# The opening of a vision-transformer tower re-ordered: a finer projection, an earlier first transpose, another order of loads

**Trace summary.** The page is one execution under the profiler, slowest core; times in us unless marked ns, Lnnn a source line. Parts: engine busy times, 40 slices in busy tenths (PEclk is TensorE's granted clock), DMA queues, the critical chain, the costliest instruction groups (busy, mean ns, idle before and its releaser), DMA issues.

```text
span 661.9 us, 11504 instructions
## 1 busy us (share of the span) xinstructions
PE 442.3 (67%) x3713; PEld 399.1 (60%) x3713; DVE 320.6 (48%) x1080; ACT 209.4 (32%) x481; POOL 202.8 (31%) x183
## 2 busy tenths in 40 slices
PE   6698232213621238999998960899997734999991
PEld 5644132211521227999887950899996533988991
DVE  1737899986668772232222223366552852222321
ACT  0036464652000003445343420324333001443440
POOL 0136334210100084443444323443431103233311
PEclk9889555555555557999999895787985755998996
DMA  8400000000300334886777323000000046798460
GB/s 288 97 0 1 0 1 1 0 1 1 110 0 0 64 95 123 220 205 183 191 191 182 75 55 67 1 1 2 2 1 1 24 130 182 198 286 227 127 195 18
DMA packets 34848, 58.78 MB, mean 89 GB/s; under 512 B 11502, under 2 KB 25886, under 8 KB 34558
## 3 DMA queue, kind: packets, MB, share of 16 engines
q1 hardware_dynamic: 27918, 48.03, 25.3%
q0 software_dynamic: 6896, 10.31, 7.4%
HBM read 50.38 MB, written 7.94 MB: 88 GB/s over the span
## 4 chain that ended last, share of the span: by engine, by line
PE 31%; DMA 25%; DVE 25%; issue 8%; SPq 4%; POOL 3%; ACT 3%; POOLq 0%; DVEq 0%; ACTq 0%
DMA y_rows<-OB,sidx 17%; PE psum L657 6%; PE psum L716 5%; PE psum L513 3%; PE psum L668 3%; DMA out_h<-OB,sidx 3%; DVE R L1236 2%; PE psum L470 2%; PE psum L766 2%; PE psum L485 2%; DMA B<-in_f_b 2%; PE psum L591 2%; POOL R L416 2%; DMA pw<-in_a_pw 2%; DVE stats L1035 1%
## 5 line engine op out<-in xcount | busy, mean ns | idle before, releaser
L657 PE MATMUL psum<-XTG,W 96*128 96x128 f32 x1032 | 128.8, 283 | 7.3 <-DMA B<-in_f_b 6.2
L657 PEld LDWEIGHTS psum<-XTG,W 96*128 96x128 f32 x1032 | 123.5, 198 | 11.2 <-DMA B<-in_f_b 9.2
L894 ACT ACTIVATE R<-psum,B 128x128 f32<-128x128 f32 x258 | 75.9, 365 | 113.7 <-PE psum L657 113.7
L668 PE MATMUL psum<-W,R 128*128 128x192 f32 x516 | 93.2, 332 | 2.3 <-ACT R L894 2.3
L668 PEld LDWEIGHTS psum<-W,R 128*128 128x128 f32 x516 | 85.1, 194 | 2.9 <-ACT R L894 2.6
L351 POOL TENSOR_TENSOR R<-R,hmask 96x888 bf16<-96x888 bf16 (+1 forms) x32 | 58.5, 1848 | 39.8 <-ACT R L913 28.5
L405 POOL DMA_INDIRECT y_rows<-OB,sidx x26 | 41.2, 1585 | 79.6 <-DMA y_rows<-OB,sidx 73.4
L894 ACT ACT_TABLE_LOAD x21 | 26.9, 1283 | 97.5 <-PEq L684 70.8
L1375 DVE TENSOR_TENSOR OB<-psum,B 128x192 f32<-128x192 f32 x43 | 15.4, 358 | 86.8 <-PE psum L668 86.0
L391 POOL DMA_INDIRECT R<-x_rows,gidx x43 | 42.2, 982 | 47.3 <-issue 36.5
L1372 DVE SCALAR_TENSOR_TENSOR gsc<-R,EOV 128x8 f32 (+1 forms) x43 | 7.1, 166 | 74.8 <-POOLq L403 74.6
(11 more groups left out here) (219 smaller groups left out, 704.7 us busy)
## 6 DMA issues: line engine op xcount, KB each, us to landing
W<-in_f_w SPq DMA_DIRECT2D x58, 576.0 KB, 4.0
B<-in_f_b SPq DMA_DIRECT2D x28, 96.0 KB, 4.4
R<-in_patches SPq DMA_DIRECT2D x2, 1152.0 KB, 8.5
x_rows<-XN SPq DMA_DIRECT2D x2, 864.0 KB, 4.3
aw<-in_a_w SPq DMA_DIRECT2D x2, 432.0 KB, 10.5
y_rows<-H SPq DMA_DIRECT2D x1, 864.0 KB, 6.0
x_rows<-H SPq DMA_DIRECT2D x1, 864.0 KB, 6.1
R<-in_patches SPq DMA_DIRECT2D x1, 768.0 KB, 4.9
```

The lines of the kernel that those rows point to most:

```text
L657: last = pe.matmul(PS[:, 2 + 2 * j + f // 3, 128 * (f % 3):128 * (f % 3 + 1)], W1[j][:, k, 128 * f:128 * (f + 1)], XTG[j][:, k, :], start= ...
L668: last = pe.matmul(PS[:, 6 + j, 0:D], HT[j][:, f, :], W2[j][:, f, :], start=(f == 0), stop=(f == FT - 1))
L894: act.activation(HT[j][:, f, :], PS[:, 2 + 2 * j + f // 3, 128 * (f % 3):128 * (f % 3 + 1)], func, bias=B1[j][:, f:f + 1], scale=1.0).then ...
```

**Old kernel.**

| | before |
|---|---|
| median of 3 runs | 662.93 us (659.70 to 665.38) |
| span of the profiled execution | 661.9 us |
| granted TensorE clock, mean of the span | 0.762 |
| VectorE busy, 0 to 14 us | 1.80 us |
| VectorE busy, 14 to 32 us | 11.62 us |
| VectorE busy, 32 to 52 us | 7.12 us |
| VectorE busy, 52 to 84 us | 27.56 us |
| VectorE busy, 84 to 156 us (rounds 2 to 7 of the softmax) | 63.50 us |

**Task.**

```python
h = patches @ W_proj.T + b_proj            # 32 images, 36 patches each, 768 -> 192
h = concatenate([cls, h], axis=1)          # 37 tokens an image, 1184 in all
# attention 0, quantised (fq = round to int8 steps)
q, k, v = fq(fq(layernorm(h)) ...)         # x @ fq(qkv_w).T + qkv_b, 192 -> 576, 12 heads
p = int_softmax(fq(q @ k.T * 0.25))        # integer exponential, then powers of two of round(sum/exp)
h = h + fq(fq(p @ v) @ fq(proj_w).T + proj_b)
h = h + moe_expert_choice(layernorm(h))    # 8 experts
h = h + causal_attention(layernorm(h))
h = h + moe_argmax(layernorm(h))           # 8 experts
```

**Patch.** The projection's pieces become 4, 8, 8, 8 and 4 images, 30 units in place of 18, and VectorE's cast of a piece is split in three. TensorE multiplies patch tiles 0 to 6, transposes the first group, and then multiplies tiles 7 and 8. VectorE works out the scales before the first group's rows are scaled, and the weights after them. The weights `a0_w` and `a0_pw` are loaded between patch tiles; the biases, constants and class token are loaded by ScalarE's queue. Some waits on the small loads move to later stages.

```diff
-IMG_CHUNKS = [(0, 12), (12, 12), (24, 8)]
+IMG_CHUNKS = [(0, 4), (4, 8), (12, 8), (20, 8), (28, 4)]
+CHUNK_OF = [0, 1, 1, 2, 2, 3, 3, 4]
+EMBED_BANK = [2, 3, 4, 5, 6, 0, 1, 3, 6]
+EVACS = [2, 2, 3, 3, 4]
...
-        EMBED_LOADS = [(0, 1), (1, 3), (3, 6), (6, 9)]
+        EMBED_LOADS = [(0, 1), (1, 2), (2, 4), (4, 6), (6, 9)]
...
-                if k == 0:
-                    sp.dma_start(vrow["b_patch"][:], row(t["b_patch"])).then_inc(s["ld_bias"], 16)
...
-            sp.dma_start(aw[0][:], t["a0_w"]).then_inc(s["ld_aw"], 16)
-            sp.dma_start(pw[0][:], t["a0_pw"]).then_inc(s["ld_aw"], 16)
+                if k == 2:
+                    sp.dma_start(aw[0][:], t["a0_w"]).then_inc(s["ld_aw"], 16)
+                    sp.dma_start(pw[0][:], t["a0_pw"]).then_inc(s["ld_aw"], 16)
...
-                pool.wait_ge(l["k_ready"], 2 * (BC * c // 12) + 1)
+                pool.wait_ge(l["k_ready"], 3 * CHUNK_OF[c] + 1)
...
+                    if n == 7:
+                        pe.wait_ge(s["embed_acc"], 5)
...
+            pe.wait_ge(s["ld_patch"], 16)
+            embed(0, 7)
             transposes(0, 0)
-            transposes(0, 1)
+            embed(7, 9)
             l = L[0]
             pe.wait_ge(s["wq_ready"], 1)
             qkv(0)
-            transposes(0, 2)
...
-            qkv(1, range(3))
+            transposes(0, 1)
             scores(0, l, QBD0[0], QKB_K, 0)
-            qkv(1, range(3, 6))
+            transposes(0, 2)
+            qkv(1)
             scores(1, l, QBD0[1], QKB_K, 2)
+            qkv(2)
             pe.wait_ge(l["n_ready"], 1)
             scores(2, l, QBD0[0], QKB_K, 0)
-            qkv(2)
-
-            pe.wait_ge(l["k_ready"], 6)
+            qkv(3)
+            qkv(4)
+
+            pe.wait_ge(l["k_ready"], 15)
...
             take_qkv(0, 6)
+            evacuate(0, (1,))
+            evac_scores(0)
             evacuate(0, (2,))
             take_qkv(6, 9)
-            evac_scores(0)
-            take_qkv(9, 11)
             quotients(0)
-            take_qkv(11, 12)
+            take_qkv(9, 12)
             evac_scores(1)
-            evac_scores(2)
             take_qkv(12, 15)
             ratio_parts(0)
+            take_qkv(15, 18)
+            evac_scores(2)
             quotients(1)
-            take_qkv(15, 18)
+            take_qkv(18, 24)
             ratio_parts(1)
+            take_qkv(24, 30)
             quotients(2)
...
-            layernorm(0, scales_and_weights)
+            stats_of(0, 0)
+            scales()
+            scale_rows(0, 0)
+            weights()
+            stats_of(0, 1)
+            scale_rows(0, 1)
+            evacuate(0, 0)
+            stats_of(0, 2)
+            scale_rows(0, 2)
...
-                for m0, m1 in ((0, 4), (4, 6)):
+                for m0, m1 in ((0, 2), (2, 4), (4, 6)):
...
             spread_qkv(0)
+            evacuate(0, 1)
+            evacuate(0, 2)
             differences(0)
             alternate(exponentials(0))
             spread_qkv(1)
...
                 if c == 0:
                     spread_qkv(2)
+                    spread_qkv(3)
+                    spread_qkv(4)
                     value_rows()
```

More of the change, by code:

```diff
@@ L219, in row @@
             return ap.partition_broadcast(128)
-        NSMALL = 10
-        EMBED_LOADS = [(0, 1), (1, 3), (3, 6), (6, 9)]
+        NSMALL = 8
+        EMBED_LOADS = [(0, 1), (1, 2), (2, 4), (4, 6), (6, 9)]
         (B157, B62, R_WQ, R_A1, R_AT, R_A2, R_PW, R_A3, AL_QKV, AL_S, AL_C, AL_P, X0, X30, NRQ, BQ, BI, CI, FL0, FL1, FL2,
@@ L233, in _ @@
                 sp.dma_start(patches[:, n0:n1, :, :], t["patches"][:, n0:n1, :, :]).then_inc(s[f"ld_patch{k}"], 16)
-                if k == 0:
-                    sp.dma_start(vrow["b_patch"][:], row(t["b_patch"])).then_inc(s["ld_bias"], 16)
[L236 to L241, removed]
-            sp.dma_start(aw[0][:], t["a0_w"]).then_inc(s["ld_aw"], 16)
-            sp.dma_start(pw[0][:], t["a0_pw"]).then_inc(s["ld_aw"], 16)
-            small = [(vrow[k][:], row(t[k])) for k in ("a0_pb", "a1_pb")]
+                if k == 2:
+                    sp.dma_start(aw[0][:], t["a0_w"]).then_inc(s["ld_aw"], 16)
+                    sp.dma_start(pw[0][:], t["a0_pw"]).then_inc(s["ld_aw"], 16)
+            small = [(vrow["a1_pb"][:], row(t["a1_pb"]))]
             small += [(gate_w[0][:], t["f0_gw"]), (gate_w[1][:], t["f1_gw"]), (gate_b[:], row(t["f1_gb"])),
-                      (bqk[0][:], t["a0_bqkv"]), (bqk[1][:], t["a1_bqkv"]), (rel[:, 1:N], t["rel"]),
+                      (bqk[1][:], t["a1_bqkv"]), (rel[:, 1:N], t["rel"]),
                       (aw[1][:], t["a1_w"]), (pw[1][:], t["a1_pw"])]
@@ L444, in _, with embed @@
         def _(pe):
-            pe.wait_ge(s["ld_patch"], 16)
-            for k, (n0, n1) in enumerate(EMBED_LOADS):
-                pe.wait_ge(s[f"ld_patch{k}"], 16)
+            def embed(n0, n1):
                 for n in range(n0, n1):
-                    if n >= 8:
-                        pe.wait_ge(s["embed_acc"], n - 7)
+                    for k, (first, _) in enumerate(EMBED_LOADS):
+                        if n == first:
+                            pe.wait_ge(s[f"ld_patch{k}"], 16)
+                    if n == 7:
+                        pe.wait_ge(s["embed_acc"], 5)
                     for k in range(KP):
-                        last = pe.matmul(PS[:, n % 8, 0:D], patches[:, n, k, :], w_patch[:, k, :],
+                        last = pe.matmul(PS[:, EMBED_BANK[n], 0:D], patches[:, n, k, :], w_patch[:, k, :],
                                          start=(k == 0), stop=(k == KP - 1))
@@ L460, in transposes @@
                     pe.wait_ge(s["ld_const"], 96)
-                    pe.wait_ge(s["embed_acc"], 8)
+                    pe.wait_ge(s["embed_acc"], 4)
+                if n == 0 and g == 1:
+                    pe.wait_ge(s["embed_acc"], 9)
                 if g == 2:
@@ L476, in qkv @@
                 b0, nb = IMG_CHUNKS[g]
-                pe.wait_ge(LN[0]["evac_a"], 4 if g else 2)
-                pe.wait_ge(LN[0]["evac_d"], 4 if g else 2)
+                pe.wait_ge(LN[0]["evac_a"], EVACS[g])
+                pe.wait_ge(LN[0]["evac_d"], EVACS[g])
+                if g == 0:
+                    pe.wait_ge(s["embed_acc"], 7)
+                if g == 1:
+                    pe.wait_ge(LN[0]["evac_a"], 4)
+                    pe.wait_ge(LN[0]["evac_d"], 4)
                 for m in ms:
                     u = 6 * g + m
-                    if u >= 2:
+                    if u >= 2 and u not in (6, 7):
                         pe.wait_ge(l["qk_evac"], u - 1)
@@ L501, in scores @@
                     pe.wait_ge(l["qk_evac"], 6)
+                if c == 1 and l is L[0]:
+                    pe.wait_ge(LN[0]["evac_a"], 3)
+                    pe.wait_ge(LN[0]["evac_d"], 3)
                 if l is L[0]:
-                    pe.wait_ge(l["k_ready"], 2 * (BC * c // 12) + 2)
+                    pe.wait_ge(l["k_ready"], 3 * CHUNK_OF[c] + 2)
                 for i in range(ST):
@@ L584, in router_logits @@
                 pe.wait_ge(l["proj_acc"], NT)
+                if a == 0:
+                    pe.wait_ge(s["ld_small"], 16 * NSMALL)
                 for g in range(3):
@@ L800, in evacuate @@
                     evacuate_group(copy, n, g, 0, LN[n]["evac_a"])
-            evacuate(0, (0, 1))
+            act.dma_start(vrow["b_patch"][:], row(t["b_patch"])).then_inc(s["ld_bias"], 16)
+            act.dma_start(sc[:], row(t["scales"])).then_inc(s["ld_scale"], 16)
+            act.wait_ge(s["mem_ready"], 1)
+            act.dma_start(H[0:B, NT - 1, :], t["cls"].partition_broadcast(B)).then_inc(s["ld_h"], 16)
+            for dst, src in ((ident[:], t["ident"]), (hmask[:], t["head_mask"]), (pmask[:], t["pair_mask"]), (imask[:], t["image_mask"]),
+                             (causal[:], t["causal"]), (erank[:], row(t["expert_rank"]))):
+                act.dma_start(dst, src).then_inc(s["ld_const"], 16)
+            act.dma_start(bqk[0][:], t["a0_bqkv"]).then_inc(s["ld_aw"], 16)
+            act.dma_start(vrow["a0_pb"][:], row(t["a0_pb"])).then_inc(s["ld_aw"], 16)
+            evacuate(0, (0,))
             l = L[0]
             act.wait_ge(s["cst_ready"], 1)
-            act.wait_ge(s["ld_small"], 16 * NSMALL)
             def take_qkv(u0, u1):
@@ L969, in col, with scales @@
                 return cst[0:n, i:i + 1]
-            def scales_and_weights():
+            def scales():
                 dve.wait_ge(s["ld_scale"], 16)
@@ L999, in scales_and_weights, with weights @@
                 then(dve.tensor_scalar(col(BQ), col(NRQ), -0.5, -0.5, ALU.mult, ALU.add))
-                dve.wait_ge(s["ld_aw"], 32)
-                dve.wait_ge(s["ld_small"], 16 * NSMALL)
+            def weights():
+                dve.wait_ge(s["ld_aw"], 64)
                 step(dve.tensor_scalar(awi[:], aw[0][:], col(R_WQ, CK), None, ALU.mult))
@@ L1020, in stats_of @@
```

(12 more changed lines are left out.)

**After the run.** Slower: a run takes 1.9% more time than it did.

| | before | changed |
|---|---|---|
| median of 4 runs | 664.15 us | 674.20 us (669.95 to 679.08) |
| ratio, with its 95% interval | | 1.0188 (1.0136 to 1.0241) |
| span of the profiled execution | 661.9 us | 677.2 us |
| first softmax reduction starts | 52.63 us | 46.93 us |
| second softmax reduction starts | 63.12 us | 62.45 us |

A forecast was written before the change was run, and what follows sets the result against it. VectorE was taken to bound the rounds from 84 us on; a first reduction 14 us earlier, mostly given back, left last casts near 76.5 against 80.15 us, about 3.5 us gained, perhaps 5: 658.5 us, between 653.5 and 662.5 us.

The forecast's parts named there:

- From 84 us on the rounds are bound by VectorE, so the change is worth what it moves the start of round 2: Rounds from round 2 on: run as before, bound by VectorE; the gain is what moves round 2's start, 84.49 us before.
- The weights are there in time, and the first softmax reduction starts near 39 us: Opening: VectorE no longer waits for projection weights until 24.65 us; first softmax reduction near 39 us, 14 us earlier than 52.63.
- that sum: Opening: seven tiles end near 21 us, first projection near 31, short units about 4, head mask 3.85, first reduction near 39.
- Most of it is given back: the second reduction starts near 53 us, the second quotients near 62 us, the third reduction ends near 72 us: Opening's softmax: second chunk's cast behind first softmax near 47 us; second reduction near 53 us, against 63.12 us before.
- Three casts of 20 images take about 5 us behind the third reduction and end near 76.5 us; the value path stays: Opening's end on VectorE: three last casts with last units about 5 us, ending near 76.5 us against 80.15; value path unchanged.
- The way to the slower side that it named: ScalarE's 30 units with ratios between finish late, last cast at 84 us, kernel 667 us; slower by over 1%: 0.04.

**Why the prediction was wrong.**

It forecast a gain of about 4.5 us, and the kernel became slower by 1.88% (1.36 to 2.41%). The main cause is two delays that the new order made in the opening, the part ahead of round 2's first exponential, which ended 14.07 us later. First, the small loads moved to ScalarE's queue ran beside all of SyncE's patches and weights: the six constants landed at about 23.2 us, and the first patch tile was late too (TensorE started at 8.05 us). With these loads put back on SyncE's queue the opening ended 7.19 us earlier. Second, GpSimd's mask of round 3 (it spreads the queries of four images over the heads) needed a cast that now stands behind round 1's softmax, and what follows that mask was late; with the cast moved ahead of that softmax the opening ended 6.28 us earlier. With both edits it ended 13.05 of 14.07 us earlier and the kernel took 661.01 us, against 663.30 us of the kernel before on the same chip.

- **From 84 us on the rounds are bound by VectorE, so the change is worth what it moves the start of round 2.** Right: from round 2's first exponential to the next layer norm's scaled rows were 85.47 us before and after.
- **The weights are there in time, and the first softmax reduction starts near 39 us.** The weights were, the reduction was not: it started at 46.93 us. The failed step is that only the two big loads were followed to their landing, and not the six constants, which the same diff moved to another queue and which the scales and GpSimd's powers wait for. They were issued between 2.1 and 5.3 us, much as before (3.0 to 5.2 us), yet landed at about 23.2 us in place of 8. When SyncE held its patches back until they had landed, they landed by 7.83 us on the same queue. The Trainium skill, "DMA: Bandwidth & Descriptors", section "Queues, rings and completion order", says that the queues of SyncE and ScalarE are rings on the same 16 DMA engines, which take turns between them packet by packet. The trace agrees that a second queue is no way past the first: in the first 30 us SyncE's queue took 62.2% of the engines' time and ScalarE's 6.0%, and the constants landed only as the traffic of both ended, near 23 us. With the loads put back the first reduction started at 39.74 us, so the rest of that sum was good to 1 us. One term in it was too early by the rows of the kernel before: tile 1 started at 10.47 us and a tile took 1.98 us, so seven tiles end near 22.4 us and not near 21. They ended at 22.28 us with the loads put back, and at 24.50 us in the changed kernel. Of the 7.19 us that came back, the late first tile had 2.2 us, the wait for the constants 3.2 us, and the last two patch tiles 1.5 us, which TensorE did at a mean granted clock of 0.73 after an idle wait, and at 1.00 with the loads put back.
- **Most of it is given back: the second reduction starts near 53 us, the second quotients near 62 us, the third reduction ends near 72 us.** The mechanism was right, as the second piece's cast did stand behind the first softmax. The second reduction started 15.5 us behind the first (14 forecast), and waited 4.10 us for the scores. A term was too small: TensorE idled until 59.94 us, came back at a granted clock of 0.50, and gave units of eight images every 1.98 us (ScalarE took them at 63.76, 65.74 and 67.71 us) in place of 1.0 us at a clock of 1.00. The second quotients stand behind those units and started at 72.84 us; the third reduction with its differences ended at 81.56 us. Of that 9.6 us lateness, 7.2 us go with the loads put back. With the loads put back and the cast moved the second quotients still started at 66.56 us in place of 62, while the first reduction was 2.4 us behind its forecast, so the forecast gain was not there even then. How much of the rest is the lower clock no run isolates.
- **Three casts of 20 images take about 5 us behind the third reduction and end near 76.5 us; the value path stays.** The value path did (4.34 us from the last cast to round 2 before, 4.55 us after). The casts are the step that failed most: 12.5 us from 81.5 to 94.0 us in place of about 4.5. The prediction saw the casts, and not who needs them. In the old order one piece held images 12 to 23, and its cast was done ahead of round 1; in the new one images 12 to 19 are a piece of their own, cast behind round 1. GpSimd idled 17.71 us for it, then ran its masks beside the casts, and the shares of round 1 (exponentials over their sum), ScalarE's ratios from them and the last six units stood behind the mask of round 3. With the shares alone taken ahead of that mask the stretch from the first reduction to round 2 fell from 51.63 to 47.13 us, with the cast ahead of the softmax to 45.52 us.
- **The way to the slower side that it named**, ScalarE's units between the ratios ending late, the last cast at 84 us and 667 us in all, is the right place: the last six units did wait behind the ratios. It had the wrong reason, since ScalarE itself was waiting 7.18 us for GpSimd's shares, and it was given too little weight: the last cast ended at 94.01 us.
- **What the finer projection is worth.** With the loads put back and the cast moved, the first reduction started at 41.42 us, 11.2 us earlier than before the change, the second 6.2 us earlier, the third 0.6 us earlier, and round 2 1.0 us later, which is within the scatter of openings (up to 1.8 us to the first reduction). The early start is real, and is given back step by step. That each later piece now stands behind a round of the softmax on VectorE, and that TensorE's units came at the lower clock, would both do that; no run parts the two.

**What to carry to other kernels.**

When a load moves to another queue, follow it to its landing together with what every other queue has in flight at that moment, and follow the small ones too: the wait is for the last of them. When work is cut into finer pieces, ask of each consumer which piece it now needs and where in the producer's fixed order that piece stands; an idle engine a step off the chain (17.71 us of GpSimd here) may hold the very item that the chain needs next. Starting a chain earlier is worth only what its last link keeps.

**What the runs showed of the hardware.**

A cast of 96x592 from int8 to bf16 took 0.46 us with GpSimd idle and about 1.9 us beside GpSimd's masks, which took 1.85 us each (3.70 us for two). VectorE's timeline of the changed kernel has one of them:

```profile
82.23 1.94 DVE L1134 CAST R<-R 96x592 bf16<-96x592 int8 x1
```

The mask beside it ran from 82.02 to 83.86 us, so the cast ended 0.31 us behind it, which fits a cast that waits out the mask and then runs. The scaling of `XI` (111x592, bf16) does the same: 0.38 us without a mask beside it, 1.68 us with one. The Trainium skill, "SBUF — State Buffer", section "SBUF: two separate sides", says that VectorE in its two-port modes and GpSimd share a port pair as an exclusive lock, held for a whole instruction. The trace agrees: the cost goes by GpSimd instructions met, not by bytes, as a cast half as wide (96x296) took 1.73 us beside a mask and 0.31 us without one. In which mode the casts ran no trace here shows.

ScalarE's own order was also held by the loads. Its queue's tenth issue took 9.10 us in the changed kernel, and 0.45 us when the patches were held back, as the timeline of ScalarE shows for the changed kernel:

```profile
6.07 9.10 ACTq L826 DMA_DIRECT2D bqk<-in_a_bqkv  x1
```

It cost nothing here, as ScalarE had no work before 30 us, but the engine stood still for that long while it issued a load into the backlog.
